# An AdaLN layer: key sums turned unmodulated, a re-ordered middle stage, and another order of the first loads and gates

## The chip, the cores and the metric

The kernel runs on one core of one Trainium2 chip. The metric is the device time of one execution in microseconds (us); a kernel's time is the median of its runs. The engines are TensorE (PE), VectorE (DVE), ScalarE (ACT), GpSimd (POOL) and SyncE (SP, which starts transfers here); each runs its own program in order and waits for others on semaphores.

## What is computed

One AdaLN layer on x of [2, 2048, 256] in float32: six modulation vectors per batch from c, linear attention with 16 heads on the modulated layer norm, and then, on a second modulated norm, a feed-forward net (256 to 1024 to 256) whose one expert of eight is chosen per batch.

```python
sa, ca, ga, sb, cb, gb = (silu(c) @ wmod).reshape(2, 6, 1, 256)   # by batch
ga, gb = (sign(g) * maximum(abs(g), 0.25) for g in (ga, gb))
h = layernorm(x) * (1 + ca) + sa
q, k, v = h @ W_qkv;  q, k = rope(q), rope(k)
qf, kf = elu(q / 4) + 1, elu(k) + 1
kv, ksum = einsum('bhtd,bhtv->bhdv', kf, v), kf.sum(tokens)
out = einsum('bhtd,bhdv->bhtv', qf, kv) / maximum(einsum('bhtd,bhd->bht', qf, ksum), 1e-6)
x = x + ga * (out @ W_out)
h = layernorm(x) * (1 + cb) + sb
e = argmax(h.mean(tokens) @ Wr + br)
x = x + gb * (relu(h @ W1[e] + b1[e]) @ W2[e] + b2[e])
```

## The kernel before

The tokens of a batch are worked in four chunks of 512 (NC = 4, four tiles of 128 tokens each). Batch 0 goes first, and parts of batch 1 are woven in. There is no scheduler: each of the five engines has one program written by hand, the order of its lines is the order of its work, and semaphores hold it. PSUM tiles are shared by name: psT takes transposes and hidden products, psG, psK and psQ the rest.

*Head.* SP and ACT load the constants; the modulation matrix comes in two pieces, a first one for shift and scale and the rest of 1 MB (CMODB), which stands behind x chunk 1 on SP. PE warms up on a zeroed tile (L1073), makes the modulation columns, the spread masks (L1190), the first turn, and the gate rows (gate_rows, L1088; shift and scale rows, L1078).

*Chunk loop.* For each chunk PE transposes the normalised xhat (turn(0, b, c), L1066; turn(1, b, c) is that of the second norm), ACT scales and shifts it (hfull) and rounds it to a high part (hhi, L542), POOL makes the low part (hlo, h_low L385). PE makes k and q as split products in three passes (L1034; chunk 0 of batch 0 in plain float32, L1110 and L1139). DVE multiplies with the rotary tables (k_products L776/777, q_products L754/755), POOL adds the halves (k_rope L406/407, q_rope L390/391), ACT makes the exponential and the relu (q_exp L566/567, k_exp L573), and DVE the feature (k_feature L784, q_feature L760). kth (L1156) then adds the transposed key features times [xhat, 1] to two halves of psG over the four chunks: 128 key dimensions by 256 columns, and a column of key sums. DVE also takes the norm statistics (L730/734) and the gates (gates, L818), and POOL makes reciprocal roots from the statistics (norm, L364 to L372); ACT or DVE normalise (L519).

*Middle stage, once a batch, behind the last kth.* v is never made: the sums are modulated, turned and sent through Wv and the gated W_out.

```python
L963 gsc = (rowmod scale + 1) * psG          # DVE, two halves
L968 hm = rowmod shift * ks + gsc            # DVE; ks are the key sums, copied by ACT
L1289 psK = transpose(hm)  ->  L659 hmT (ACT copy)  ->  L1302 psG = wv . hmT
L978 kvbd = psG * mask (DVE)  ->  L1315 psQ = kvbd . wout_g  ->  L668 kvw (ACT copy)
```

For each chunk c, den_product (L1171) multiplies q features with the key sums, den_scale (DVE, L834) takes the reciprocal rden, rden_spread (L1182) spreads it over 128 rows of psK, rden_wide (ACT, L580) copies it to tk, q_scale (POOL, L400; DVE for chunk 0) makes qs, and out_product (L1202) multiplies qs with kvw; residual (DVE) adds it to x. rden_spread(c) and den_product(c) share psK, so each waits for what the other's result is read by. In the middle stage of batch 0, turns and the first key product of batch 1 are woven in; in that of batch 1, the first hidden tiles.

*Expert stage.* hidden(t) makes a tile of the hidden layer in psT in three passes, with ACT's relu (L621) and DVE's split (L880/882), and project(t) multiplies it into psK or psQ (all L1034); hidden runs three tiles ahead. ACT rounds the weights (L605, w2_high L612), POOL multiplies w2 with the gate (L418) and makes the low parts (L412, w2_low L422). project(0) stands behind hidden(3).

## Time and profile before

| what | value |
|---|---|
| runs | 352.96, 353.60, 353.81 us; median 353.6 us |
| profiled execution | 352.47 us, span 350.7 us |
| granted TensorE clock, mean | 0.989 |
| PE busy | 333.4 us (95%), 2110 instructions |
| DVE busy | 249.9 us (71%), 410 |
| POOL busy | 175.7 us (50%), 180 |
| ACT busy | 161.0 us (46%), 280 |
| chain that ended last, by engine | PE 61%, DVE 13%, POOL 8%, ACT 7%, issue 6%, DMA 2% |

The span is what the profile sees of the program; the execution's own time is 1.8 us longer. Busy shares are over the whole span; the chain's shares say who was waited for. Matmuls in float32 are recorded as two passes each, so a product's count in the timeline is twice that in the program's order.

### The profile page before, as it was taken

Reading aid. Unit: us, or ns where it says so; the run is one execution under the profiler, and the core shown is the slowest. Engines: PE = TensorE matmul, PEld = TensorE weight load, DVE = VectorE, ACT = ScalarE, POOL = GpSimd, SP = SyncE. Lnnn points to the kernel's source line nnn. Section 1 sums busy time; section 2 is a strip of 40 time slices with the busy share of each in tenths; the row PEclk is TensorE's granted clock in tenths of the full one; section 3 lists DMA queues with packets and bytes.
Section 4 is the critical chain, followed back from the end, with each engine's and each line's share of the span. In section 5 each row is a group of like instructions: output and inputs, shape, how many; then the busy total and the mean of one; then the engine's idle time right before and its main releaser. Section 6 shows DMA issues by size and latency. Waiting matters only on the chain.

```text
span 350.7 us, 5538 instructions
## 1 busy us (share of the span) xinstructions
PE 333.4 (95%) x2110; PEld 289.8 (83%) x2110; DVE 249.9 (71%) x410; ACT 161.0 (46%) x280; POOL 175.7 (50%) x180
## 2 busy tenths in 40 slices
PE   7999996899999898899999999999999999999996
PEld 4758795779888686688989899999999999999995
DVE  4586799979576866867899954747967896473442
ACT  1568745774768764425496422233433222222220
POOL 2457798479785954589999300014980830000000
PEclk9699999999999999999999999999999999999999
DMA  8990100000000016000000045101001001010011
GB/s 265 385 350 22 41 2 1 0 2 2 0 1 2 0 11 245 2 1 0 2 0 3 0 149 168 62 0 35 29 0 62 0 3 60 2 60 2 0 60 62
DMA packets 14620, 18.31 MB, mean 52 GB/s; under 512 B 1538, under 2 KB 12674, under 8 KB 14594
## 3 DMA queue, kind: packets, MB, share of 16 engines
q1 hardware_dynamic: 13794, 16.90, 14.3%
q10 hardware_dynamic: 800, 1.05, 0.9%
q8 instruction: 17, 0.28, 0.3%
q14 instruction: 9, 0.07, 0.1%
HBM read 13.76 MB, written 4.19 MB: 51 GB/s over the span
## 4 chain that ended last, share of the span: by engine, by line
PE 61%; DVE 13%; POOL 8%; ACT 7%; issue 6%; DMA 2%; SPq 1%; DVEq 0%; POOLq 0%; ACTq 0%
PE psT L1034 21%; PE psQ L1034 14%; PE psK L1034 13%; PE psQ L1202 4%; PE psG L1202 3%; DMA rawcat<-wmod 2%; PE psG L1156 2%; DVE a L880 2%; DVE qf L760 2%; ACT hhi L542 2%; ACT hfull L542 1%; POOL hlo L385 1%; PE psK L1110 1%; DVE stats L730 1%; ACT h2T L519 1%
## 5 line engine op out<-in xcount | busy, mean ns | idle before, releaser
L621 ACT ACTIVATE act<-psT,b1c 128x512 f32<-128x512 f32 x64 | 43.9, 687 | 112.1 <-PE psT L1034 81.5
L880 DVE CAST a_late<-act 128x512 fp32r<-128x512 f32 x32 | 17.1, 535 | 31.9 <-ACT act L621 31.9
L412 POOL TENSOR_TENSOR w1split<-rawcat,w1split 128x256 fp32r<-128x256 f32 x16 | 14.9, 938 | 46.3 <-ACT w1split L605 46.3
L1034 PE MATMUL psT<-h2hi_even,w1split 128*128 128x512 f32 x128 | 35.8, 401 | 0.0
L880 DVE CAST a<-act 128x512 fp32r<-128x512 f32 x32 | 22.5, 705 | 18.0 <-ACT act L621 17.9
L1034 PE MATMUL psT<-h2hi_odd,w1split 128*128 128x512 f32 x128 | 35.2, 397 | 0.0
L1156 PE MATMUL psG<-xhat,kf 128*128 128x257 f32 x128 | 29.6, 383 | 4.3 <-DVE kf L784 3.9
L882 DVE TENSOR_TENSOR a<-act,a 128x512 fp32r<-128x512 f32 x32 | 32.5, 1015 | 1.1
L1156 PEld LDWEIGHTS psG<-xhat,kf 128*128 128x128 f32 x128 | 23.8, 189 | 9.7 <-DVE kf L784 5.6
L882 DVE TENSOR_TENSOR a_late<-act,a_late 128x512 fp32r<-128x512 f32 x32 | 28.6, 893 | 1.1
L730 DVE BATCH_NORM_STATS2 stats<-xres 128x6 f32<-128x256 f32 x64 | 22.4, 412 | 4.4 <-DMA xres<-x 4.2
L431 POOL TENSOR_TENSOR xres<-xres,gb_b 128x1024 f32<-128x1024 f32 x8 | 21.0, 2660 | 8.9 <-DVE gb_b L874 8.9
L1034 PEld LDWEIGHTS psT<-h2hi_even,w1split 128*128 128x128 f32 x128 | 22.2, 190 | 3.0
L1034 PEld LDWEIGHTS psT<-h2hi_odd,w1split 128*128 128x128 f32 x128 | 22.0, 190 | 2.9
L1034 PE MATMUL psK<-w2hi,a 128*128 128x256 f32 x128 | 23.7, 283 | 0.0
L1034 PE MATMUL psK<-w2hi,a_late 128*128 128x256 f32 x128 | 23.6, 282 | 0.0
L1034 PE MATMUL psQ<-w2hi,a_late 128*128 128x256 f32 x128 | 23.6, 282 | 0.0
L1034 PE MATMUL psQ<-w2hi,a 128*128 128x256 f32 x128 | 23.6, 282 | 0.0
L1034 PEld LDWEIGHTS psK<-w2hi,a 128*128 128x128 f32 x128 | 20.9, 191 | 1.5 <-issue 0.3
L1034 PEld LDWEIGHTS psK<-w2hi,a_late 128*128 128x128 f32 x128 | 21.0, 191 | 1.3
L1034 PEld LDWEIGHTS psQ<-w2hi,a 128*128 128x128 f32 x128 | 20.9, 191 | 1.2
L1034 PEld LDWEIGHTS psQ<-w2hi,a_late 128*128 128x128 f32 x128 | 20.8, 191 | 1.2
(164 smaller groups left out, 849.8 us busy)
## 6 DMA issues: line engine op xcount, KB each, us to landing
rawcat<-w SPq DMA_DIRECT2D x4, 1024.0 KB, 6.3
xres<-x SPq DMA_DIRECT2D x7, 512.0 KB, 9.3
out<-xres SPq DMA_DIRECT2D x7, 512.0 KB, 2.9
rq<-ropeq SPq DMA_DIRECT2D x4, 512.0 KB, 10.3
rawcat<-wmod SPq DMA_DIRECT2D x1, 1024.0 KB, 8.5
xres<-x ACTq DMA_DIRECT2D x1, 512.0 KB, 3.5
rawcat<-wmod SPq DMA_DIRECT2D x1, 512.0 KB, 5.5
tq<-wqk ACTq DMA_DIRECT2D x1, 512.0 KB, 6.7
```

Of the source, the lines that this page charges most:

```text
L385: pool.tensor_tensor(hlo[j][:], hfull[j][:], hhi[j][:].bitcast(F32), ALU.subtract).then_inc(s_hlo, 1)
L412: pool.tensor_tensor(w1split[:, f, 1, :, :], w1raw[:, :, at], w1split[:, f, 0, :, :].bitcast(F32), ALU.subtract).then_inc(s_w1, 1)
L431: pool.tensor_tensor(v, v, gb_b2[:].unsqueeze(1).to_broadcast([P, TPC, D]), ALU.add).then_inc(s_xb, 1)
L542: last = act_e.activation(h[:, k, :], turn_ps(n, b, c)[:, k, :], ACT.Identity, bias=modcol[:, b, SA, k:k + 1], scale=modcol[:, b, CA, k:k ...
L621: act_e.activation(act[t % 2][:], psT[:, t % 2, :], ACT.Relu, bias=b1c[:, b, f:f + 1]).then_inc(s_act, 1)
L730: last = dve.bn_stats(stats[:, i, r, :], xres[:, b, TPC * c + r, :])
L760: dve.scalar_tensor_tensor(qf[:, :, toks(c)], uq[:], 1.0, tq[:], ALU.min, ALU.add).then_inc(s_qf, 1)
L880: dve.tensor_copy(ahi[t % RING], act[t % 2][:]).then_inc(s_ahi, 1)
L882: dve.tensor_tensor(alo[t % RING], act[t % 2][:], ahi[t % RING].bitcast(F32), ALU.subtract).then_inc(s_a, 1)
L1034: mm = pe.matmul(ps, lhs[k][a], rhs[k][r], start=first and j == 0, stop=last and j == len(passes) - 1, skip_group_check=shared)
L1156: mm = pe.matmul(psG[:, f, 0:D + 1], kf[c % 2][:, r, f * P:(f + 1) * P], xhat[c][:, r, :], start=(c == 0 and r == 0), stop=(c == NC - 1 an ...
L1202: mm = pe.matmul((psG, psQ)[c % 2][:, r // 2, (r % 2) * D:(r % 2 + 1) * D], qs[c % 2][:, f, r * P:(r + 1) * P], kvw[:, f, :], start=(f == ...
```

## The change

Key sums. kth is two columns wider: xhat now ends in the columns 0, 1, 0. Its sums are copied out of psG as they are (gkeep: half 0 by DVE, half 1 by ACT, the key sums with them), transposed, and the scale 1 + ca is applied per row in two ACT copies to hmT. The shift is a third term of the wv product: wvsa, the shift vectors through Wv, is made once in shift_through_wv on PE and copied by DVE; ksrow, a row of key sums beside a row of zeros, comes from two more transposes of gkeep. The shift and scale rows, their four ACT copies and the four DVE passes of gsc and hm go.

Banks. The kvw product goes to a bank of psG instead of psQ; rden_spread(0, 1) goes to psQ; the masks to psG.

Order. The gate matrix of attention is a load of its own (CGATE, 256 KB) ahead of x chunk 1; the rest (768 KB) follows rk. The first turn comes ahead of the masks on PE and its modulation ahead of their copies on ACT; turn(0,0,1) ahead of gate_rows(1). On DVE gates(0) goes behind the first key products, gates(1) from chunk 2 to chunk 1. Statistics, norms and normalisation of chunks 1 to 3 of batch 1 go into the middle stage of batch 0. In both middle stages both den products come ahead of the wv product and rden_spread(1) ahead of den_product(2). For batch 1, q_rope(1,3) moves behind q_scale(1) on POOL, q_exp(1,3) behind two relus on ACT, den_product(3) behind hidden(2) and rden_spread(3) behind out_product(2) on PE.

```diff
...
+        xhat = [sb(f"xhat{p}", [P, TPC, D + 3], at=att) for p in range(NC)]
...
-        hm = tk_flat[:, 512:1024].rearrange("p (f n) -> p f n", f=2)
+        gkeep = tk_flat[:, 0:2 * (D + 3)].rearrange("p (f n) -> p f n", f=2)
...
+            load(wmod_sb[:, :, 2 * D:3 * D], rows(wmod)[:, :, 2 * D:3 * D], CGATE)
             sp.dma_start(xres[:, 0, tiles(1), :], xv[0, :, tiles(1), :]).then_inc(s_x[1], 16)
-            load(wmod_sb[:, :, 2 * D:], rows(wmod)[:, :, 2 * D:], CMODB)
             load(rk[:], ropek, CRK)
+            load(wmod_sb[:, :, 3 * D:], rows(wmod)[:, :, 3 * D:], CMODB)
...
-                    if b + 1 < B and c == NC - 1:
-                        norm(0, b + 1, 1)
-                    if b + 1 < B and c == NC - 1:
-                        norm(0, b + 1, 2)
-                    q_rope(b, c)
+                    if (b, c) != (B - 1, NC - 1):
+                        q_rope(b, c)
...
-                    h_low(b + 1, 0)
+                    norm(0, b + 1, 1)
+                else:
+                    q_rope(b, NC - 1)
                 q_scale(b, 2)
                 if b + 1 < B:
-                    norm(0, b + 1, 3)
+                    h_low(b + 1, 0)
+                    norm(0, b + 1, 2)
                 norm(1, b, 0)
                 q_scale(b, 3)
                 if b == B - 1:
                     w2_low(0, 0)
                 if b + 1 < B:
                     norm(1, b, 1)
+                    norm(0, b + 1, 3)
...
                 act_e.wait_ge(s_G, b * KP + KP)
+                act_e.activation(gkeep[:, 1, :], psG[:, 1, 0:D + 3], ACT.Copy).then_inc(s_Hm[1], 1)
                 if b >= 1:
...
-                    last = act_e.activation(ks_bd[:, f, :], mh[:], ACT.Copy, scale=ks[:, f:f + 1])
+                    last = act_e.activation(ks_bd[:, f, :], mh[:], ACT.Copy, scale=gkeep[:, f, D + 1:D + 2])
...
+            modulate(0, 0, 0)
             spread_masks()
-            modulate(0, 0, 0)
...
+                act_e.wait_ge(s_HT, b + 1)
+                for k in range(KD):
+                    last = act_e.activation(hmT[:, k, :], psK[:, 1, k * D:(k + 1) * D], ACT.Copy,
+                                            scale=modcol[:, b, CA, k:k + 1])
+                last.then_inc(s_HTe, 1)
...
-                    normalise_first(b + 1, 2)
+                    q_exp(b, NC - 1)
...
-                act_e.activation(kvw[:].rearrange("p f n -> p (f n)"), psQ[:, 1, :], ACT.Copy).then_inc(s_kvwe, 1)
-                q_exp(b, NC - 1)
+                act_e.activation(kvw[:].rearrange("p f n -> p (f n)"), psG[:, 1, :], ACT.Copy).then_inc(s_kvwe, 1)
                 rden_wide(b, 1)
                 if b == B - 1:
                     relu(0)
+                    relu(1)
+                    q_exp(b, NC - 1)
                 else:
                     modulate(0, b + 1, 0)
                 rden_wide(b, 2)
-                if b == B - 1:
-                    relu(1)
+                if b + 1 < B:
+                    normalise_first(b + 1, 1)
                 rden_wide(b, 3)
                 if b + 1 < B:
-                    normalise_first(b + 1, 3)
+                    normalise_first(b + 1, 2)
...
                     normalise(b, 1)
                     modulate(0, b + 1, 1)
                     modulate(1, b, 0)
+                    normalise_first(b + 1, 3)
                     modulate(1, b, 1)
...
+                if n == 1:
+                    dve.tensor_copy(wvsa[:], psT[0:B, 1, 0:D]).then_inc(s_wvsa, 1)
...
-            gate_parts()
-            gates(0)
...
+                    if (b, c) == (0, 0):
+                        gate_parts()
+                        gates(0)
                     if c == NC - 1 and b == 0:
-                        norm_stats(0, b + 1, 1)
                         mod_columns(1)
                     if (b, c) == (B - 1, NC - 1):
                         h2_split(0)
-                    if c == NC - 1:
                         k_feature(b, c)
-                    if (b, c) == (B - 1, NC - 1):
                         h2_low(0)
-                    elif c >= 1:
+                    if c >= 1:
                         q_feature(b, c - 1)
-                    if b + 1 < B and c == NC - 1:
-                        norm_stats(0, b + 1, 2)
-                    if c < NC - 1:
+                    if (b, c) == (0, NC - 1):
+                        k_feature(b, c)
+                    if (b, c) != (B - 1, NC - 1):
                         q_products(b, c)
-                    if c == 2 and b == 0:
+                    if c == 1 and b == 0:
                         gates(1)
...
-                dve.wait_ge(s_ks, b + 1)
-                for f in range(2):
-                    last = dve.scalar_tensor_tensor(gsc[:, f, :], rowmod[:, b, 1, :], 1.0, psG[:, f, 0:D],
-                                                    ALU.add, ALU.mult)
-                last.then_inc(s_gsc, 1)
-                dve.wait_ge(s_gsc, b + 1)
-                for f in range(2):
-                    last = dve.scalar_tensor_tensor(hm[:, f, :], rowmod[:, b, 0, :], ks[:, f:f + 1], gsc[:, f, :],
-                                                    ALU.mult, ALU.add)
-                last.then_inc(s_Hm, 1)
+                dve.tensor_copy(gkeep[:, 0, :], psG[:, 0, 0:D + 3]).then_inc(s_Hm[0], 1)
+                dve.wait_ge(s_HT, b + 1)
+                dve.tensor_copy(ksrow[:, :, :], psG[0:B, 1, D:2 * D].rearrange("p (f n) -> p f n", f=2)).then_inc(s_ksr, 1)
...
                 if b == B - 1:
-                    q_feature(b, NC - 2)
-                q_products(b, NC - 1)
+                    den_scale(b, 1)
...
                 q_scale(b)
-                den_scale(b, 1)
+                if b + 1 < B:
+                    norm_stats(0, b + 1, 1)
+                else:
+                    q_products(b, NC - 1)
...
-                    norm_stats(0, b + 1, NC - 1)
+                    norm_stats(0, b + 1, 2)
...
+                    norm_stats(0, b + 1, NC - 1)
...
+            den_scale(B - 1, 3)
...
+            def shift_through_wv():
+
+                pe.wait_ge(s_modcol, 1)
+                pe.wait_ge(s_const[CWV], 16)
                 for k in range(KD):
-                    mm = pe.matmul(psG[:, 0, :], sTb[:, k, :], wmod_sb[:, k, 0:2 * D], start=(k == 0),
-                                   stop=(k == KD - 1))
-                mm.then_inc(s_rows, 1)
+                    pe.matmul(psT[0:B, 1, 0:D], modcol[:, :, SA, k], wv_sb[:, k, :], start=(k == 0),
+                              stop=(k == KD - 1))
...
-                pe.wait_ge(s_const[CMODB], 16)
+                pe.wait_ge(s_const[(CGATE, CMODB)[g]], 16)
...
-                            mm = pe.matmul(psG[:, f, 0:D + 1], kf[c % 2][:, r, f * P:(f + 1) * P], xhat[c][:, r, :],
+                            mm = pe.matmul(psG[:, f, 0:D + 3], kf[c % 2][:, r, f * P:(f + 1) * P], xhat[c][:, r, :],
...
+                if c == 1 and b + 1 < B:
+                    pe.wait_ge(s_qm, b * NC + NC)
+                elif c >= 1:
                     pe.wait_ge(s_qs, b * NC + 1)
-                elif c >= 2:
+                if c >= 2:
                     pe.wait_ge(s_rw, b * (NC - 1) + c - 1)
...
+            pe.wait_ge(s_const[CEYE], 16)
+            turn(0, 0, 0)
             spread_masks()
-            turn(0, 0, 0)
...
                     if (b, c) not in EARLY:
                         k_product(b, c)
+                        if c + 1 < NC:
+                            turn(0, b, c + 1)
                         if (b, c) == (0, 0):
                             gate_rows(1)
-                        if c + 1 < NC:
...
-                        mm = pe.transpose(psK[:, 1, k * D + f * P:k * D + (f + 1) * P], hm[:, f, k * P:(k + 1) * P],
-                                          ident[:])
+                        pe.transpose(psK[:, 1, k * D + f * P:k * D + (f + 1) * P], gkeep[:, f, k * P:(k + 1) * P],
+                                     ident[:])
+                for f in range(2):
+                    mm = pe.transpose(psG[0:B, 1, D + f * P:D + (f + 1) * P], gkeep[:, f, D + 1 - b:D + 3 - b],
+                                      ident[:])
                 mm.then_inc(s_HT, 1)
-
+                den_product(b, 0)
+                den_product(b, 1)
...
+                    at = slice(h * (P // 2), (h + 1) * (P // 2))
                     for k in range(KD):
-                        mm = pe.matmul(psG[:, 1, h * P:(h + 1) * P], wv_sb[:, k, h * P:(h + 1) * P],
-                                       hmT_halves[:, k, :, h * (P // 2):(h + 1) * (P // 2)],
-                                       start=(k == 0), stop=(k == KD - 1))
+                        pe.matmul(psG[:, 1, h * P:(h + 1) * P], wv_sb[:, k, h * P:(h + 1) * P],
+                                  hmT_halves[:, k, :, at], start=(k == 0), stop=False)
+                    mm = pe.matmul(psG[:, 1, h * P:(h + 1) * P], wvsa[:, h * P:(h + 1) * P], ksrow[:, :, at],
+                                   start=False, stop=True)
...
                 rden_spread(b, 0)
-                if b == B - 1:
-                    den_product(b, 1)
...
-                        mm = pe.matmul(psQ[h * (P // 2):(h + 1) * (P // 2), 1, f * D:(f + 1) * D], kvbd[:, h, f, :],
...
+                rden_spread(b, 1)
                 den_product(b, 2)
-                rden_spread(b, 1)
...
-                den_product(b, 3)
+                if b + 1 < B:
+                    den_product(b, 3)
                 out_product(b, 1)
-                rden_spread(b, 3)
                 if b == B - 1:
                     hidden(2)
+                    den_product(b, 3)
+                else:
+                    rden_spread(b, 3)
                 out_product(b, 2)
+                if b == B - 1:
+                    rden_spread(b, 3)
...
```

On PE, the head from the modulation columns to the second chunk's first product; xhat0 and xhat1 are chunks 0 and 1, qf and rawcat hold the operands of the gate rows, mh the mask. Before:

```order
L1046 MATMUL psQ<-sT,rawcat 128x2 x8
L1190 MATMUL psK<-ident,mh 32x128 x4
L1066 MATMUL psT<-ident,xhat0 128x128 x8
L1088 MATMUL psG<-rawcat,qf 128x256 x2
L1110 MATMUL psK<-tq,hfull0 128x256 x8
L1088 MATMUL psG<-rawcat,qf 128x256 x2
L1066 MATMUL psT<-ident,xhat1 128x128 x8
```

and now:

```order
L1042 MATMUL psQ<-sT,rawcat 128x2 x8
L1062 MATMUL psT<-ident,xhat0 128x128 x8
L1188 MATMUL psG<-ident,mh 32x128 x4
L1085 MATMUL psG<-rawcat,qf 128x256 x2
L1106 MATMUL psK<-tq,hfull0 128x256 x8
L1062 MATMUL psT<-ident,xhat1 128x128 x8
L1085 MATMUL psG<-rawcat,qf 128x256 x2
```

The first turn has passed the masks, and the second turn the second gate rows.

On PE, the middle stage of batch 1 from the first output product (qs0, qs1 are the scaled q of even and odd chunks; psK from uk and spread is rden_spread, psK from qf and ks_bd den_product, psT hidden, psK from w2hi project(0)). Before:

```order
L1202 MATMUL psG<-kvw,qs0 128x256 x8
L1182 MATMUL psK<-uk,spread 128x128 x4
L1171 MATMUL psK<-qf,ks_bd 32x128 x8
L1202 MATMUL psQ<-kvw,qs1 128x256 x8
L1182 MATMUL psK<-uk,spread 128x128 x4
L1034 MATMUL psT<-h2hi_even,w1split 128x512 x4
L1034 MATMUL psT<-h2lo_even,w1split 128x512 x2
L1202 MATMUL psG<-kvw,qs0 128x256 x8
L1034 MATMUL psT<-h2hi_even,w1split 128x512 x4
L1034 MATMUL psT<-h2lo_even,w1split 128x512 x2
L1034 MATMUL psK<-w2hi,a0 128x256 x2
```

and now:

```order
L1202 MATMUL psG<-kvw,qs0 128x256 x8
L1180 MATMUL psK<-uk,spread 128x128 x4
L1202 MATMUL psQ<-kvw,qs1 128x256 x8
L1030 MATMUL psT<-h2hi_even,w1split 128x512 x4
L1030 MATMUL psT<-h2lo_even,w1split 128x512 x2
L1167 MATMUL psK<-qf,ks_bd 32x128 x8
L1202 MATMUL psG<-kvw,qs0 128x256 x8
L1180 MATMUL psK<-uk,spread 128x128 x4
L1030 MATMUL psT<-h2hi_even,w1split 128x512 x4
L1030 MATMUL psT<-h2lo_even,w1split 128x512 x2
L1030 MATMUL psK<-w2hi,a0 128x256 x2
```

The last den product has moved behind hidden(2), and the last spread behind the third output product, next to hidden(3) and project(0).

## Rows read from the trace of the kernel before

**Rows 1.** Windows: stretch, us, PE PEld DVE ACT POOL (x), PEclk, DMA share, GB/s.

```profile
170.00:200.00 30.00, 29.91 (x201) 26.91 (x201) 29.55 (x36) 19.38 (x41) 25.27 (x23) 1.00 0.00 1
```

**Rows 2.** Timeline, PE, head: start us, us, engine line operation [idle before <- releaser].

```profile
11.93 2.05 PE L1088 MATMUL psG<-rawcat,qf 128*128 128x256 f32 x4 [0.73 <-DMA rawcat<-wmod]
...
18.05 1.03 PE L1088 MATMUL psG<-rawcat,qf 128*128 128x256 f32 x4
...
18.91 1.04 PE L1066 MATMUL psT<-ident,xhat 128*128 128x128 f32 x8
```

**Rows 3.** Windows, PE alone, head.

```profile
5.00:8.50 3.50, 2.88 (x19) 1.00 1.05 359
8.50:9.00 0.50, 0.50 (x10) 0.60 1.05 350
15.30:15.60 0.30, 0.30 (x2) 0.80 1.02 369
```

**Rows 4.** Timeline, DVE and PE, chunks 2 and 3 of batch 0.

```profile
41.35 1.51 DVE L784 SCALAR_TENSOR_TENSOR kf<-uk,tk 128x1024 f32<-128x1024 f32 x1 [2.40 <-ACT tk L573]
...
50.03 2.39 DVE L818 SCALAR_TENSOR_TENSOR gate<-qf 64x512 f32<-64x512 f32 x2
...
55.44 3.74 PE L1156 MATMUL psG<-xhat,kf 128*128 128x257 f32 x16 [1.37 <-DVE kf L784]
...
60.50 3.74 PE L1156 MATMUL psG<-xhat,kf 128*128 128x257 f32 x16 [1.32 <-DVE kf L784]
```

**Rows 5.** Chain that ended last, both middle stages: start us, us, what.

```profile
77.85 0.57 PE psK L1171 x16
...
151.42 2.33 POOL qs L400
...
157.51 0.89 PE psK L1182 x8
...
159.80 3.45 PE psG L1202 x16
```

**Rows 6.** Timeline, first middle stage.

```profile
64.07 1.04 PE L1066 MATMUL psT<-ident,xhat 128*128 128x128 f32 x8
...
66.30 0.66 PE L1289 MATMUL psK<-ident,tk 128*128 128x128 f32 x4 [0.59 <-DVE tk L968]
...
67.65 1.16 PE L1302 MATMUL psG<-uk,wv_sb 128*128 128x128 f32 x8
...
70.03 1.08 PE L1315 MATMUL psQ<-wout_g,uk 128*64 128x256 f32 x8 [0.33 <-DVE uk L978]
...
73.34 3.62 PE L1202 MATMUL psG<-kvw,qs 128*128 128x256 f32 x16
...
74.83 2.92 POOL L400 TENSOR_TENSOR qs<-qf,tk 128x1024 f32<-128x1024 f32 x1 [2.60 <-ACT tk L580]
...
105.68 3.71 PE L1156 MATMUL psG<-xhat,kf 128*128 128x257 f32 x16 [0.33 <-ACT hhi L542]
```

**Rows 7.** Timeline, middle stage of batch 1.

```profile
137.19 1.28 PE L1034 MATMUL psT<-h2hi_even,w1split 128*128 128x512 f32 x4
...
144.50 1.27 POOL L390 TENSOR_TENSOR tq<-tq,uq 128x512 f32<-128x512 f32 x1 [6.99 <-DVE uq L755]
...
147.04 1.06 ACT L566 ACTIVATE uq<-tq 128x1024 f32<-128x1024 f32 x1 [0.50 <-POOL tq L391]
...
148.12 3.62 PE L1202 MATMUL psG<-kvw,qs 128*128 128x256 f32 x16
...
158.44 0.60 ACT L580 ACTIVATE tk<-psK 128x512 f32<-128x512 f32 x1 [4.60 <-PE psK L1182]
...
162.52 0.42 ACT L612 ACTIVATE w2hi<-rawcat 128x256 fp32r<-128x256 f32 x1 [0.24 <-POOL qs L400]
...
163.01 0.74 POOL L422 TENSOR_TENSOR w2lo<-rawcat,w2hi 128x256 fp32r<-128x256 f32 x1 [0.53 <-ACT w2hi L612]
...
164.46 0.40 PE L1034 MATMUL psK<-w2hi,a 128*128 128x256 f32 x2
```

88 lines of the change are left out of this document (37 added, 51 removed).

## The prediction

> **What bounds the kernel now.** I read the busy time by stretches first, then the chain of work that ended last, then the timeline around every place where TensorE (PE) stands still. From 170 to 200 us PE is busy for 29.91 of 30.00 us and VectorE (DVE) for 29.55 [rows 1]; the chain runs on PE from there to the end. So the two feed-forward halves cannot get shorter: what the change brings or costs is decided before project(0), the first product of the experts' second layer, by how early PE gets there. Ahead of it PE stands still in short waits of 0.3 to 1.4 us, and runs one stretch at half clock. The reader should therefore follow one number, by how much PE is ahead of the kernel before, from place to place.
>
> **The head.** gate_rows(0) waits 0.73 us for the big gate load and takes 2.05 us for four passes, where the same four take 1.03 at 18.05 [rows 2]: the granted clock is 1.00 up to 8.50, falls to 0.50 in the half microsecond after it (mean 0.60) and rises between 15.30 and 15.60 (mean 0.80) [rows 3], that is from 2.4 to 1.2 GHz and back. With a load of its own, of 256 KB ahead of x chunk 1 instead of 1 MB behind it, gate_rows(0) starts as soon as the turn and the masks are through, about 0.5 us sooner. The work that this brings forward is still at half clock, so 0.3 us is left when the clock is back. Then turn(0,0,1) goes ahead of gate_rows(1): it started 18.91 - 18.05 = 0.86 us later for that product [rows 2]. ScalarE (ACT), GpSimd (POOL) and then everything in the first chunk hang on this turn. **+1.15 us** (0.3 if the load comes no sooner and half the turn is lost again to DVE; 2.6 in the first rival). Nothing is gained from the shift and scale rows that go (two products on PE, four copies on ACT): PE then waits for the low part of h anyway. x chunk 1 lands some 0.7 us later (256 KB more ahead of it) and its statistics with it; its normalised form is still ready before the turn needs it. Extra memsets delay the warm-up by some 0.2 us, which ends in a wait for the first load.
>
> **Third chunk of batch 0.** gates(1), 2.39 us on DVE at 50.03, stood between the key products and the key feature of chunk 2 [rows 4]. Moved to chunk 1 it falls where DVE idles 2.40 us for ACT [rows 4], so it costs nothing there; if that cover were gone it would cost up to its 2.39. The feature for chunk 2 comes early and PE's wait of 1.37 us ahead of kth(0,2) goes [rows 4]. Against it stands shift_through_wv on PE: two products of 256 columns, four passes of sixteen that take 3.45 in the output product [rows 5], 0.87 us. **+0.5** (0 to 1.4). For kth(0,3) the statistics of batch 1 leave DVE's list, the key products start when the last ones end, and the wait of 1.32 us goes [rows 4]. **+1.3** (0.6 to 1.5). The kth products are two columns wider, 259 for 257, and 64 of them add 0.2 us on PE: **-0.2**.
>
> **First middle stage.** Before, PE goes from the turn at 64.07 to the first output product at 73.34, 9.27 us, with a wait of 0.59 for the modulated sums (two DVE passes behind an ACT copy) and den and q products of DVE in between [rows 6]. Now one DVE copy and one ACT copy run under the turn, the q products are done earlier, and PE's list is: turn 1.0, six transposes 0.65, two den products 1.15, the wv product 1.35, spread 0.9, kvw 1.0, spread 0.95, den 0.6, in all 7.6 us. The wv product is twelve passes where 67.65 shows eight in 1.16, and kvw has 1.08 at 70.03 [rows 6]; den and spread have 0.57 and 0.89 in the chain's rows [rows 5]. The scaled ACT copies replace a plain one and lie under the den products. **+1.7** (0 to 2.0). From the output product to kth(1,0) the kernel before needs 105.68 - 73.34 = 32.34 us [rows 6]. The same work follows, but POOL now holds three norm chains between its scalings, normalise_first(1,3) sits ahead of the second ACT modulation of batch 0, and the statistics of the last chunk stand on DVE ahead of residual(0,2), so turn(0,1,1) waits for it about 0.95 us. My walk ends at 32.5: **-0.2** (-1.9 to +0.8).
>
> **Last middle stage.** From hidden(0) at 137.19 to the first output product at 148.12 it is 10.93 us [rows 7]. The same list as above, with two hidden tiles at 1.4 (from 158.40, where the spread ends, to 159.80 [rows 5]) and a wait of 0.45 for q_scale(0), which now has to be through before the second spread, gives 10.2: **+0.7** (0 to 1.2).
>
> Then a **new wait**. Before, spread(3) at 157.51 stands ahead of hidden(2) and the third output product [rows 5]. ACT widens it at 158.44, POOL scales q with it, ACT makes w2hi at 162.52 and POOL w2lo at 163.01, and PE arrives at project(0) only at 164.46 [rows 7]: all of it is covered by hidden(2), the output product of 3.45 [rows 5] and hidden(3). In the changed order spread(3) comes after that product, as den(3) had to wait for the q feature, whose rotation moved behind q_scale(1) on POOL. From the first output product: 3.45, spread 0.9, second output product 3.6, hidden(2) 1.45, den 0.6 make 10.0. The other engines take: q_scale(1) until 2.55, two rotation halves of 1.27 each, the two exponentials of which the first is 1.06 [rows 7], the widening, q_scale(2), until 10.25. So PE waits 0.3, then output 3.4 and spread 0.9 end at 14.6. Behind it lie, in series, the widening 0.60, q_scale(3) 2.33, w2hi 0.42, w2lo 0.74 [rows 5, 7] and four semaphores of some 0.08: project(0) at 19.05. PE alone would be there at 16.0. Before it was 164.46 - 148.12 = 16.34. **-2.7** (0 if PE has cover that I don't see, -4.0 if the scalings stretch as at 74.83, 2.92 for 2.33 [rows 5, 6]). Behind the waiting project(0) stand the last output product and every later tile; DVE's residual(3) waits for that product as it did before.
>
> **The sum.** 1.15 + 0.5 + 1.3 - 0.2 + 1.7 - 0.2 + 0.7 - 2.7 = 2.25 us less. The profiled execution took 352.47 us for a span of 350.7, so it would come to 350.2; it stands 1.1 below the median of the three runs, 353.6, and against that median I predict **351.3 us**.
>
> **Rivals.**
> *The clock is back one stretch earlier.* Now the turn, the masks and gate_rows(0) follow each other from 9.2 us without a gap, where before PE stood still ahead of 11.93 [rows 2]. If that lifts the clock at about 12 us instead of 15.4, gate_rows(0) takes half as long, the first key product starts with its operand at 12.9 and the turn moves by 2.55 instead of 1.15: 349.9 us. Against it: in the low stretch before, the transposes alone did not lift it; it rose only after gate rows and key products [rows 2, 3]. The Trainium skill (TensorE: Matmul & The Clock Gate, Part 4: PE-mode transpose) says that transposes do not count as PE work for the clock in the way that matmuls do. By that rule the clock stays low until 15.4 as before; the low clock after the transposes here agrees.
>
> *No new wait at project(0).* If the chain behind spread(3) is covered after all, 2.7 comes back: 348.6 us. For it speaks only that ACT and POOL have little else there; against it the series of rows above.
>
> *The lead is eaten in the first middle stage.* The norm chains and q_scale share POOL, and ACT waits for the last norm before it can modulate chunk 1. If that chain, not PE, ends last from the start, the 1.7 and the 0.7 do not come: 353.7 us, no difference. Before, ACT idled for POOL's norms right there, which speaks for it; that POOL gets there earlier speaks against.
>
> *The new wait costs the clock* (slower). While PE waits for w2lo it stands still for about three microseconds. If the clock falls there as it did after 8.50, for as long as until 15.4, half of 6.8 us is lost, 3.4 us, in a part that PE bounds; and if the scalings on the way run at 2.92 as at 74.83 [rows 6], two of them add 1.2: 355.9, and 354.7 with the clock alone. It decides as soon as both together cost more than 2.25. For it: at the head the clock fell after 3.5 us in which PE was busy for 2.88 [rows 3]. Against it: it is 1.00 from 170 to 200 [rows 1], and the products behind the two waits of 1.3 us take 3.74 both times [rows 4]. The Trainium skill (TensorE: Matmul & The Clock Gate, section Why this matters for your kernels) warns that idle gaps between bursts of matmuls send the clock back to its lower level. By that rule this rival is the likelier the longer the gap; the rows here show no gap of that length once the clock is up.
>
> **How the numbers follow.** Chances: forecast 0.50, clock earlier 0.13, no new wait 0.07, lead eaten 0.17, clock lost 0.13. A measurement of this kernel tells about 0.3% from no change, 1.06 us, so faster means under 352.5 and slower over 354.7. The first three cases are faster: 0.70. The eaten lead is no difference: 0.17. The lost clock is slower: 0.13. The range goes from 348.6, the case without the new wait, to 354.5, which leaves out the lost clock and the lower end of the unknown costs. The forecast's own range is 349.5 to 352.8.
>
> **What would show it.** In the profile of the changed kernel: turn(0,0,1) at about 17.8 us; no wait of kth(0,2) and kth(0,3) for the key feature; the first output product 7.6 us after the turn that opens the middle stage; and a PE wait of about 2.7 to 3 us just ahead of project(0), ended by w2lo of POOL. The prediction is wrong if that last wait is missing or twice as long, if kth(1,0) is not some 4.3 us earlier than before, or if the granted clock falls anywhere after 16 us.

## The result: slower, with a new wait ahead of project(0)

The changed kernel takes 355.63 us (median of 6 runs, 354.36 to 357.04) against 353.14 for the kernel before: ratio 1.0089, interval 1.0062 to 1.0116 (ratio and interval are worked out from all runs of both kernels; the quotient of the two medians is 1.0071). The forecast was 351.3, faster than before, and its range ended at 354.5. The profiled execution took 354.36 us, span 352.5, at a mean granted clock of 0.995; it is the shortest of the six. The others have 0.990 (355.24, 355.30, 355.97) and 0.986 (356.40, 357.04).

The one number to follow is PE's lead over the kernel before, in us, taken from the starts in the two timelines; the forecast lead is the prediction's terms added up to that place:

| place | before | after | lead | forecast lead |
|---|---|---|---|---|
| turn(0,0,1) | 18.91 | 15.97 | 2.94 | 1.15 |
| turn that opens the first middle stage | 64.07 | 61.83 | 2.24 | 2.75 |
| first output product of batch 0 | 73.34 | 70.34 | 3.00 | 4.45 |
| kth(1,0) | 105.68 | 102.87 | 2.81 | 4.25 |
| hidden(0) | 137.19 | 134.37 | 2.82 | 4.25 |
| first output product of batch 1 | 148.12 | 145.40 | 2.72 | 4.95 |
| project(0) | 164.46 | 165.39 | -0.93 | 2.25 |
| span | 350.7 | 352.5 | -1.8 | 2.25 |

The timeline of the changed kernel, PE alone, head and chunks of batch 0 (columns as in [rows 2]):

```profile
9.18 1.06 PE L1062 MATMUL psT<-ident,xhat 128*128 128x128 f32 x8
...
10.53 1.13 PE L1085 MATMUL psG<-rawcat,qf 128*128 128x256 f32 x4
...
15.97 1.09 PE L1062 MATMUL psT<-ident,xhat 128*128 128x128 f32 x8 [0.40 <-ACT xhat L535]
...
22.43 0.50 PE L1030 MATMUL psK<-wqk_hi,hhi 128*128 128x256 f32 x2 [1.07 <-POOL hlo L389]
...
27.06 0.74 PE L1030 MATMUL psQ<-hhi,wqk_hi 128*128 128x512 f32 x2 [0.62 <-DVE uq L754]
...
29.98 3.67 PE L1152 MATMUL psG<-xhat,kf 128*128 128x259 f32 x16
...
41.95 3.77 PE L1152 MATMUL psG<-xhat,kf 128*128 128x259 f32 x16 [0.97 <-DVE kf L783]
...
54.18 5.42 PE L1152 MATMUL psG<-xhat,kf 128*128 128x259 f32 x24
```

The first turn and the gate rows run at full speed here (1.06 and 1.13 against 1.97 and 2.05 before): the clock did not fall at the head of this execution. The waits for the key feature ahead of kth(0,2) and kth(0,3) [rows 4] have shrunk to 0.39 in all (ahead of the second half of kth(0,3), at 59.98). Three new ones stand ahead of them: 1.07 for h's low part, 0.62 for DVE's q products, 0.97 for the key feature of chunk 1.

Middle stages and project(0), PE alone:

```profile
61.83 1.04 PE L1062 MATMUL psT<-ident,xhat 128*128 128x128 f32 x8
...
64.46 0.71 PE L1308 MATMUL psG<-uk,wv_sb 128*128 128x128 f32 x4
65.10 0.48 PE L1310 MATMUL psG<-ksrow,wvsa 2*128 2x128 f32 x2
65.52 0.71 PE L1308 MATMUL psG<-uk,wv_sb 128*128 128x128 f32 x4
66.16 0.48 PE L1310 MATMUL psG<-ksrow,wvsa 2*128 2x128 f32 x2
66.57 1.16 PE L1180 MATMUL psK<-uk,spread 128*128 128x128 f32 x8
...
70.34 3.72 PE L1202 MATMUL psG<-kvw,qs 128*128 128x256 f32 x16
...
145.40 3.72 PE L1202 MATMUL psG<-kvw,qs 128*128 128x256 f32 x16
...
165.39 0.77 PE L1030 MATMUL psK<-w2hi,a 128*128 128x256 f32 x2 [3.38 <-POOL w2lo L426]
```

Where the last wait comes from stands in the chain of work that ended last, from 151 us on (start us, us, what; short pieces of issue left out):

```profile
151.41 1.04 ACT tq L572
152.45 0.49 ACT tk L585
...
153.01 2.94 POOL qs L404
...
156.00 3.72 PE psG L1202 x16
159.72 0.91 PE psK L1180 x8
...
160.65 0.61 ACT tk L585
...
161.33 2.37 POOL qs L404
...
163.72 0.43 ACT w2hi L609
...
164.22 1.08 POOL w2lo L426
```

This is the predicted series, a little longer: q_scale(2) stretched to 2.94, the third output product, the late spread, the widening, q_scale(3), w2hi, w2lo stretched to 1.08. In [rows 5] the chain of the same stretch ran on PE from 157.51.

The granted clock around the wait (windows: stretch, us, PE busy with its count, clock as a share of full speed, DMA share, GB/s; some stretches are left out):

```profile
162.00:163.00 1.00, 0.01 (x1) 1.00 0.00 0
164.00:164.50 0.50, 0.00 (x0) 1.00 0.00 0
164.50:165.00 0.50, 0.00 (x0) 0.85 0.00 0
165.00:165.40 0.40, 0.01 (x1) 0.50 0.00 0
166.00:167.00 1.00, 1.00 (x6) 0.50 0.07 16
168.00:169.00 1.00, 1.00 (x6) 0.87 0.00 0
```

PE stood still from 162, the clock fell to 0.50 before work came, and rose again after 168: project(0) ran at half clock, and the last output product started at 168.09, 2.20 behind the kernel before (165.89). Of these 2.20, 0.93 were there at project(0), so another 1.27 us were lost behind the wait.

### The profile page after: what moved, and what is told of

Its sections match the earlier page's. It is cut to its first block, busy times and chain, and to the rows that moved or that the text cites. A ratio compares the mean times of both kernels' runs of the same rounds, so it can differ in the third digit from the quotient of the medians.

```text
span 352.5 us, 5568 instructions
## 1 busy us (share of the span) xinstructions
PE 335.8 (95%) x2122; PEld 291.4 (83%) x2122; DVE 249.5 (71%) x407; ACT 159.5 (45%) x278; POOL 176.9 (50%) x184
## 4 chain that ended last, share of the span: by engine, by line
PE 63%; POOL 14%; ACT 10%; DVE 9%; issue 3%; DVEq 0%; ACTq 0%; POOLq 0%
PE psT L1030 25%; PE psK L1030 13%; PE psQ L1030 13%; POOL qs L404 4%; PE psG L1152 2%; DVE kf L783 2%; ACT h2T L524 2%; PE psG L1069 2%; POOL tk L410 1%; ACT h2T L551 1%; POOL hlo L389 1%; DVE qf L759 1%; PE psK L1180 1%; POOL tq L395 1%; POOL tk L411 1%
## 5 line engine op out<-in xcount | busy, mean ns | idle before, releaser
L1152 PE MATMUL psG<-xhat,kf 128*128 128x259 f32 x128 | 29.7, 384 | 2.7 <-DVE kf L783 2.4
L881 DVE TENSOR_TENSOR a<-act,a 128x512 fp32r<-128x512 f32 x32 | 31.5, 985 | 1.1
L881 DVE TENSOR_TENSOR a_late<-act,a_late 128x512 fp32r<-128x512 f32 x32 | 27.8, 868 | 1.1
L1030 PE MATMUL psK<-w2hi,a 128*128 128x256 f32 x128 | 24.8, 292 | 3.4 <-POOL w2lo L426 3.4
L1030 PEld LDWEIGHTS psK<-w2hi,a 128*128 128x128 f32 x128 | 21.8, 199 | 5.0 <-DVE a L881 3.8
L404 POOL TENSOR_TENSOR qs<-qf,tk 128x1024 f32<-128x1024 f32 x6 | 14.8, 2464 | 15.1 <-ACT tk L585 15.1
```

What stands on the lines that cost most here:

```text
L404: pool.tensor_tensor(qs[c % 2][:], qf[:, :, toks(c)], rwide[c % 2].unsqueeze(1).to_broadcast([P, 2, CH]), ALU.mult).then_inc(s_qs, 1)
L881: dve.tensor_tensor(alo[t % RING], act[t % 2][:], ahi[t % RING].bitcast(F32), ALU.subtract).then_inc(s_a, 1)
L1030: mm = pe.matmul(ps, lhs[k][a], rhs[k][r], start=first and j == 0, stop=last and j == len(passes) - 1, skip_group_check=shared)
L1152: mm = pe.matmul(psG[:, f, 0:D + 3], kf[c % 2][:, r, f * P:(f + 1) * P], xhat[c][:, r, :], start=(c == 0 and r == 0), stop=(c == NC - 1 an ...
```

## The experiments

My theory after the result: the late spread makes the wait, and the wait with the clock behind it turns a gain into a loss. The main rival: the lead would have been lost anyway, since DVE or POOL sets the start of the expert stage. Times are medians. The runs came in three series, each on a chip of its own, and each ratio is to the kernel before in the same series; its medians there were 353.45, 352.43 and 351.71 us. Code shown is shortened, with comments added.

**The late order undone** (e3_order_back). In the changed kernel, chunk 3 of batch 1 goes back to the old order on four engines.

```diff
+                    q_rope(b, c)                      # POOL, chunk loop, (1, 3) too
                     for f in range(LEAD):
                         w2_gate(0, f)
                 q_scale(b, 1)
-                    q_rope(b, NC - 1)
...
+                    q_exp(b, NC - 1)                  # ACT, b = 1
                 rden_wide(b, 1)
                     relu(0)
...
                     den_scale(b, 1)
+                    q_products(b, NC - 1)             # DVE, b = 1, ahead of the kv mask
...
+                den_product(b, 3)                     # PE
                 out_product(b, 1)
+                rden_spread(b, 3)
                     hidden(2)
-                    den_product(b, 3)
                 out_product(b, 2)
-                    rden_spread(b, 3)
```

> The changed kernel with the last chunk of batch 1 put back as before: rotation in POOL's loop, products ahead of the kv mask on DVE, exponentials ahead of the wide copies on ACT, den_product(3) ahead of the second output product and rden_spread(3) ahead of hidden(2). Theory: project(0) no longer waits, the 2.7 us that PE is ahead at the first output product are kept, the clock stays up: project(0) at about 162 us, time 350.3 to 351, ratio 0.993. Rival A (putting it back brings back the older waits of den and q products in the stage): only 1.5 us of the lead are kept, 352, ratio 0.997. Rival B (w2lo or DVE's split of the hidden tiles is late anyway): 353 or more, ratio 1.000.

Measured: 350.76 us, ratio 0.9938 (0.9914 to 0.9963). The theory holds. In its profile (one with low clock at the head, so that project(0) is at 164.25 and not at 162) PE goes from the output product to project(0) without the wait:

```profile
147.45 3.72 PE L1200 MATMUL psG<-kvw,qs 128*128 128x256 f32 x16
...
153.57 3.72 PE L1200 MATMUL psQ<-kvw,qs 128*128 128x256 f32 x16 [0.94 <-POOL qs L404]
...
164.25 0.40 PE L1028 MATMUL psK<-w2hi,a 128*128 128x256 f32 x2
```

That is 16.80 us, against 19.99 in the changed kernel and 16.34 before. All the rest of the change together is worth 0.62%, 2.2 us (2.7 by the medians). This version beats both kernels.

**The late spread alone, in the kernel before** (the wait on DVE that protects its operand is not shown).

```diff
-                rden_spread(b, 3)
                 if b == B - 1: hidden(2)
                 out_product(b, 2)
+                rden_spread(b, 3)              # b = 1; b = 0 as it was
```

> The kernel before with one edit: for batch 1 rden_spread(3) goes behind the third output product on PE (with the wait on DVE that protects its operand). Theory (a late spread alone makes the loss): PE waits about 3.5 us for w2lo ahead of project(0), the clock falls behind the wait, and the time rises by 3.5 plus 1.3 to 3.4 us: 358 to 360, ratio 1.014 to 1.020. Rival A (the wait costs, the clock nothing): 356.6, ratio 1.010. Rival B (the wait is hidden in the kernel before, the loss comes from other parts of the change): 353.1, ratio 1.000.

Measured: 356.35 us, ratio 1.0086 (1.0057 to 1.0116), rival A's case, whose 1.010 lies in the interval: the wait alone makes the loss. Its profile:

```profile
168.70 0.47 PE L1036 MATMUL psK<-w2hi,a 128*128 128x256 f32 x2 [3.03 <-POOL w2lo L422]
```

From the first output product to project(0) it takes 168.70 - 149.15 = 19.55 us, against 16.34 before. The clock stayed at 1.00 there; of the six runs four have a mean clock of 0.990, as before, and two 0.985 and 0.981, which are no slower than the others (354.87 and 356.36).

**The changed kernel again.**

> The changed kernel once more, unedited, to see which parts of its time differ between executions. In its first profile the clock did not fall at the head (the kernel before lost it from 8.5 to 15.4 us) and fell for 3.5 us behind the wait at project(0). Theory: the head loses the clock in most executions (mean clock 0.990, or 0.986 where it falls at project(0) too), the wait at project(0) of 3.4 us is there in all of them; median 355.5, ratio 1.006 to 1.010. Rival: the first profile is the rule, the clock falls behind the wait in most executions and the spread of 354.4 to 357.0 comes from how long it stays low there; then this profile shows no low clock at the head and a longer one at project(0).

Measured: 355.30 us, ratio 1.0105 (1.0076 to 1.0134), as the theory has it but for a ratio just over its bound. The wait at project(0) is the same, 3.39 us, and this time the clock did not fall behind it:

```profile
163.00:165.00 2.00, 0.00 (x0) 1.00 0.00 0
165.00:166.00 1.00, 0.07 (x1) 1.00 0.00 0
166.00:168.00 2.00, 2.00 (x15) 1.00 0.03 8
```

(windows as above). So the loss of the wait's length is in both profiles, the loss of the clock in one. The head was at half clock in the second, but only from about 10.7 to 14 us. From turn(0,0,1) to the end of the span the first takes 352.5 - 15.97 = 336.5 us, the second 352.1 - 16.57 = 335.5, so the clock behind the wait costs some 1 us where it falls.

**Another order at the end.**

```diff
                 if t == LEAD:
+                    out_product(B - 1, NC - 1)     # ahead of project(0), was behind it
                 project(t - LEAD)
```

> The changed kernel with one edit: the last output product goes ahead of project(0), so that PE has 3.5 us of work between q_scale(3) and w2lo. In the changed kernel's profile PE waits 3.38 us for w2lo from 162.0 us and its clock then stands at 0.50 until about 168. Theory (the wait at project(0) and the low clock behind it are the loss): PE waits only about 1.7 us, for q_scale(3), the clock stays at 1.00, the next hidden tile starts at about 168.8 us instead of 171.4, and the time is 2.7 us or more below the changed kernel, 352.9 or less, ratio 0.999 or less. Rival A (the wait alone costs, the clock nothing): 1.7 us less, 353.9, ratio 1.002. Rival B (another chain, on DVE or POOL, sets the expert stage's start anyway): no gain, 355.6, ratio 1.009.

Measured: 355.00 us, ratio 1.0065 (1.0041 to 1.0089), less than the theory asked for. PE's waits from 165 us on (engine line <- what, us in total, times, longest):

```profile
PE psK L1030 <- POOL w2lo L426: 2.6, 2, 1.6
PE psQ L1202 <- POOL qs L404: 1.7, 1, 1.7
```

The wait of 3.4 became 1.7, as expected, and two new ones, 2.6 in all, appear for the next low parts: POOL was 9.53 of 10 us busy from 170 to 180. POOL's low parts of the second weights begin only behind q_scale(3), so a late q_scale(3) was not repaired by PE's order. That is rival B: POOL bounds here, once its work starts late. From turn(0,0,1) to the end of the span this profile takes 354.8 - 18.06 = 336.7 us, no less than the changed kernel's.

**The wait filled.**

```diff
                     hidden(t)
+                if t == LEAD:
+                    pe.wait_ge(s_x2, (B - 1) * NC + 2)
+                    for n in range(15):            # 7 in the second try
+                        pe.matmul(psQ[:, 0, 0:D], kvw[:, 0, 0:P], kvw[:, 0, :], start=True, stop=True)
                 project(t - LEAD)
```

> The changed kernel with 15 extra products (kvw by kvw into a free bank, 30 passes, about 3.2 us, results overwritten) on PE between hidden(3) and project(0): the wait is filled with work and nothing else moves. Theory (the low clock behind the wait is a loss of its own): the clock stays at 1.00, project(0) starts at 165.4 us as before and the next hidden tile at 170.1 instead of 171.4; the time falls by 1.3 us, to 354.3, and by more if other executions lose more than the profiled one; no run shows a mean clock of 0.986. Rival A (the clock costs nothing, or the slower executions come from the head): time 355.6 as before, ratio 1.009. Rival B (PE needed the time for something else): slower than 355.6.

Measured: 357.68 us, ratio 1.0120. I had sized the fill wrongly: 30 passes took 6.64 us, not 3.2, and pushed project(0) back, so this run says nothing of the clock. With 7 products:

> The changed kernel with the wait at project(0) filled by 7 extra products, 14 passes of 0.216 us = 3.0 us (15 products, 30 passes, took 6.64 us in the earlier run and pushed project(0) back). Theory (the wait costs its length, the low clock behind it a little in some executions): project(0) starts where it does without the fill, no low clock behind it, median lower than that of the changed kernel in the same call by 0.3 to 1.3 us. Rival A (the clock behind the wait is a main loss): lower by 2 us or more. Rival B (the clock there costs nothing): the same within 0.3 us.

Measured: 354.09 us, ratio 1.0073 (1.0045 to 1.0100), 1.2 below the changed kernel in the same series by medians, 0.8 by means, with none of seven runs below 0.990. That is in the theory's range. The profile shows why: project(0) starts 19.99 us after the output product, as without the fill, the clock stays at 1.00, and from turn(0,0,1) to the end of the span it takes 353.4 - 17.75 = 335.7 us, like the unfilled kernel where the clock did not fall. So the fill gives back what the clock cost, no more; the intervals overlap, and its size in the median is not settled.

How often the clock falls behind the wait can be estimated from the mean clocks. Of the versions with the new head and without a long wait 56 of 91 runs have 0.993 or more, and none less than 0.988. Of the twelve runs of the changed kernel two have 0.995, seven 0.990 and three 0.986. If the head goes alike in both, the clock falls behind the wait in most executions. This is an estimate, as a mean does not show where the clock was lost.

**The head alone, in the kernel before** (loads, first turns, masks, ACT's first copies; gates(0) behind the first q products):

> The kernel before with the head of the change alone: the gate load of 256 KB split off ahead of x chunk 1, the rest of it behind rk, the first turn ahead of the masks, masks in psG, their copies behind the first modulation, turn(0,0,1) ahead of gate_rows(1), gates(0) behind the first q products. Theory: turn(0,0,1) comes 0.9 us earlier at low clock and 2.9 us earlier in the executions in which the clock does not fall (some 3 of 6); of it some 0.5 us arrive at the first middle stage; time 352.5, ratio 0.996 to 0.998. Rival A (the whole lead arrives): 351, ratio 0.993. Rival B (the gates behind the products on DVE give all of it back): 353.5, ratio 1.000.

Measured: 351.27 us, ratio 0.9984 (0.9961 to 1.0007). In its profile turn(0,0,1) is at 16.58, 2.33 earlier than in [rows 2], and the turn that opens the middle stage at 62.94, 1.13 earlier: half of it is lost in chunks 0 and 1, as the theory has it. The interval holds the theory's ratios and rival B's, so the time alone does not decide between them.

**The gates' places**, on the kernel with the old late order. First gates(1) back in chunk 2 (e7_gates1_back):

```diff
-                    if c == 1 and b == 0:
+                    if c == 2 and b == 0:
                         gates(1)
```

> e3_order_back with gates(1) back at chunk 2 of batch 0, as in the kernel before. The forecast had it free at chunk 1 and worth 1.37 us at chunk 2. Theory (DVE is full in both chunks, the move only shifts the wait): PE's wait of about 1 us ahead of kth(0,1) goes, one of 1.0 to 1.6 us comes back ahead of kth(0,2); from turn(0,0,1) to the turn that opens the middle stage it is 45.9 us in e3_order_back, and here within 0.5 us of that; time 350.5 to 351.2, ratio 0.994. Rival (the forecast's sizes): the stretch is 1.4 us longer, time 352, ratio 0.998.

Then gates(0) further back (e8_gates0_later):

```diff
-                    if (b, c) == (0, 0): gate_parts(); gates(0)     # behind k_products
                     q_products(b, c)
+                    if (b, c) == (0, 0): gate_parts(); gates(0)
```

> e3_order_back with gate_parts and gates(0) behind the first q products on DVE instead of between the key products and them. In e3_order_back the two passes of gates(0) take 3.44 us there, against 1.38 in the kernel before, and the q products behind them come late: PE waits for them ahead of q_product(0,1). Theory: that wait of 0.6 us goes, kth(0,0) comes 0.2 to 0.8 us sooner after turn(0,0,1), where it is 13.65 us in e3_order_back; the time falls by at most 0.5 us, ratio 0.992 to 0.994. Rival (the passes stretch there as well and the first key feature comes late instead): kth(0,0) waits for it, nothing is gained.

Both edits (e11_gates_both):

> e3_order_back with both edits of the two kernels above: gates(1) back at chunk 2, gates(0) behind the first q products. Theory: from turn(0,0,1) to the turn that opens the middle stage 45.2 to 45.7 us instead of 45.9; time 350.0 to 351.0, ratio 0.992 to 0.995. Rival (both moves matter as forecast): 1 us or more away from e3_order_back in either direction.

Measured: 351.90 (ratio 0.9999, 0.9973 to 1.0024), 350.40 (0.9958, 0.9936 to 0.9980) and 353.03 us (1.0008, 0.9984 to 1.0033). From turn(0,0,1) to the opening turn the three profiles need 47.28, 45.81 and 47.11 us, against 45.87 with neither edit. So gates(1) in chunk 1 is worth 1.4 us, beyond my theory's 0.5. gates(0) behind the q products gains nothing, which is the rival: PE then waits 0.52 us for the key feature ahead of kth(0,0). The stretches of PE, start to start, in us:

| from the place before to | before | changed | old late order | the same, gates(1) in chunk 2 |
|---|---|---|---|---|
| kth(0,0), from turn(0,0,1) | 13.02 | 14.01 | 13.65 | 13.64 |
| kth(0,1) | 10.99 | 11.97 | 12.34 | 11.42 |
| kth(0,2) | 12.52 | 12.23 | 12.22 | 12.54 |
| the opening turn | 8.63 | 7.65 | 7.66 | 9.68 |

The 1.4 us are the forecast's 1.37 only by luck. In chunk 1 the gates are not free, they cost 12.34 - 11.42 = 0.92; ahead of kth(0,2) their going saves 0.32; the other 2.02 come behind kth(0,2). With gates(1) in chunk 2 that last stretch takes 9.68, longer than the 8.63 before, although batch 1's statistics have left DVE's list there too: the forecast's gain at kth(0,3), put down to the statistics, hangs on the gates' move.

**No third term** (the shift is left out of v), on the kernel with the old late order:

```diff
-                    mm = pe.matmul(psG[...], wvsa[...], ksrow[:, :, at], start=False, stop=True)
```

> The changed kernel with the last chunk's order put back (e3_order_back), and without the shift's third term in the wv product: the shift is left out of v, the rest is computed. In e3_order_back the two products of two rows take 0.41 us each start to start, where the forecast had 0.36 us for both together. Theory: each middle stage is 0.8 us shorter from its opening turn or hidden tile to the first output product (8.5 to 7.7, 11.1 to 10.3 us), and the time falls by 1.0 to 1.6 us against e3_order_back's 350.76, to 349.4, ratio 0.990. Rival (DVE or ACT, not PE, sets the first output product in one or both stages): 0 to 0.5 us, ratio 0.993.

Measured: 349.31 us, ratio 0.9924 (0.9903 to 0.9945). In the first middle stage the opening turn is at 62.60 and the output product at 70.03, 7.43 us where the third term needed 8.51: the wv sum takes 1.04 us on PE without it (65.23 to 66.27), 2.11 with it in the changed kernel. In the last stage it is 134.07 to 145.14, 11.07 us, the same as with it, the rival's case in that stage. There DVE's den, q and mask passes end last: PE waits 1.45 us for the mask pass.

**The middle alone** (e12_middle_alone): the kernel with both gate edits, and the head of the kernel before.

> e11_gates_both with the head of the kernel before: loads, masks, turns, gates(0) and ACT's first copies as there. What is left of the change are the unmodulated key sums, the statistics and norms moved into the middle stage, and the order of both middle stages except the last chunk of batch 1. Theory (head and middle add up): turn(0,0,1) at 18.9 us or later, low clock at the head in every execution (0.990), 0.8 us gained to the first output product and 0.3 to 1 us at kth(0,3), shift_through_wv pays 0.95: time 352.4 to 353.0, ratio 0.996 to 1.000. Rival (the middle stages alone make e3_order_back's gain): 351, ratio 0.994.

Measured: 355.71 us, ratio 1.0096 (1.0061 to 1.0131), slower than either bound. Its profile shows a cost that neither had put down:

```profile
25.54 0.50 PE L1026 MATMUL psK<-wqk_hi,hhi 128*128 128x256 f32 x2 [1.94 <-POOL hlo L388]
```

and the windows of PE there:

```profile
24.00:25.00 1.00, 0.00 (x0) 1.00 1.09 344
25.00:26.00 1.00, 0.46 (x3) 1.00 1.04 328
26.00:27.00 1.00, 1.00 (x8) 0.55 0.18 59
27.00:29.00 2.00, 2.00 (x11) 0.50 0.03 8
29.00:30.00 1.00, 1.00 (x8) 0.74 0.00 0
```

The shift and scale rows that the change takes away ran for 1.88 us just here in the kernel before. Without them PE waits, and behind the wait the clock fell for some 3 us; five of the six runs have a mean clock of 0.985 or 0.986. Another 1.06 us are lost behind kth(0,2), where PE needs 9.69 us as in the run with gates(1) in chunk 2. The theory that head and middle add up falls: alone in the kernel before, the head is worth 0.2%, not clear of nothing; with the middle in place it is worth 0.9% (1.0096 against 1.0008 for the same kernel with the new head). The rival, that the middle stages alone make the gain, falls too.

## Why the prediction was wrong, step by step

**New wait: mechanism right, size too small.** The forecast had a loss of 2.7 us against the kernel before, 19.05 from the output product to project(0); it took 19.99, a loss of 3.65. The lower end named, scalings stretched as at 74.83, is what happened to q_scale(2), 2.94 for 2.33, and, unforeseen, to w2lo, 1.08 for 0.74. The late spread in the kernel before shows the cause apart from all else.

**The clock behind the wait: a rival at 0.13 that should have weighed more.** The first profile shows it as described, only shorter, 1.27 us instead of 3.4; the second does not. The rival gave 354.7 to 355.9, and the median of 355.63 lies in that by luck: its sum had 3.4 us for the clock, and more of the gap to the forecast is in the chunks and the two middle stages below. In how many executions it fell is only estimated, above. The Trainium skill (TensorE: Matmul & The Clock Gate, section Why this matters for your kernels) warns of idle gaps between bursts; the trace agrees in one of the two profiled executions with the same gap.

**Chunks 0 to 3: the step that failed.** The terms +0.5, +1.3 and -0.2 stood for 1.6 us gained; from turn(0,0,1) to the opening turn the change loses 0.70 (45.86 us for 45.16). From kth(0,1) to the opening turn it did gain 1.27 of the 1.6. But chunks 0 and 1, which I had at nothing, lost 0.99 and 0.98. For chunk 1, "it costs nothing there" was the wrong sentence: I compared the gates' length with an idle gap of 2.40 and took every length as fixed. The move of gates(0) into chunk 0 has no term in the sum at all. DVE's timeline of the changed kernel:

```profile
20.86 3.76 DVE L817 SCALAR_TENSOR_TENSOR gate<-qf 64x512 f32<-64x512 f32 x2
24.65 1.23 DVE L753 TENSOR_TENSOR tq<-psQ,rq 128x1024 f32<-128x1024 f32 x1
...
37.08 2.57 DVE L817 SCALAR_TENSOR_TENSOR gate<-qf 64x512 f32<-64x512 f32 x2
39.68 2.21 DVE L783 SCALAR_TENSOR_TENSOR kf<-uk,tk 128x1024 f32<-128x1024 f32 x1
```

and POOL's beside them:

```profile
20.02 2.35 POOL L389 TENSOR_TENSOR hlo<-hfull,hhi 128x1024 fp32r<-128x1024 f32 x1 [0.82 <-ACT hhi L547]
22.33 1.75 POOL L410 TENSOR_TENSOR tk<-tk,uk 128x512 f32<-128x512 f32 x1
...
37.34 1.76 POOL L394 TENSOR_TENSOR tq<-tq,uq 128x512 f32<-128x512 f32 x1
39.06 1.76 POOL L395 TENSOR_TENSOR tq<-tq,uq 128x512 f32<-128x512 f32 x1
```

In the run with the old head (e12_middle_alone) the two passes of gates(0) take 1.38 us; POOL stood idle for 4.06 us until 23.13 (DVE and POOL):

```profile
20.78 1.38 DVE L815 SCALAR_TENSOR_TENSOR gate<-qf 64x512 f32<-64x512 f32 x2
...
23.13 2.36 POOL L388 TENSOR_TENSOR hlo<-hfull,hhi 128x1024 fp32r<-128x1024 f32 x1 [4.06 <-ACT hhi L543]
```

Beside POOL they take 3.76 in the changed kernel. The key feature takes 2.21 where it took 1.51 [rows 4], and 1.51 already had POOL beside its start; with POOL idle when it starts it takes 1.19 (at 54.20 before). So the 2.39 of gates(1) [rows 4] was a length beside a busy POOL too. In chunk 0 the q products come late behind the long gates, and 0.87 of the 0.99 is lost between the next turn and the q product, with PE's wait of 0.62. In chunk 1 the feature starts 0.28 later after kth(0,0) than before and takes 0.70 longer. POOL's own passes stretch as well, 1.75 where a 128x512 pass takes 1.30 (L406 at 25.22 before). The Trainium skill (SBUF — State Buffer, section Who interferes with whom) says that a DVE instruction with two inputs in SBUF contends with a GpSimd instruction that reads SBUF. The trace agrees: gates and feature have two such inputs and stretch, q and k products have one (the other is in PSUM) and keep their 1.2 us. By that rule the gates should be moved to where POOL rests. No run here did that with the new head, so what it would bring is not shown.

**Nothing is gained from the rows that go: true, but they were cover.** The rows stood in PE's wait for h's low part, 1.07 us here, 1.94 with the old head. In the first profile their going costs next to no time, since the key product starts 6.46 us after turn(0,0,1), against 6.41 before; with the old head the clock fell behind the wait.

**The head: right where the clock fell as before, more in other executions.** I gave 1.15 us; profiles with the low clock up to 15 us have 0.85 to 1.2 (turn at 18.06 to 17.73). The first profile has 2.94, since the clock did not fall, and four others 2.1 to 2.35 (turn at 16.81 to 16.57), with the low clock only from about 10.5 to 14 us. The rival had it back at about 12, which no profile shows; a shorter low clock is still its reason for a larger lead. Of the 91 runs counted above 56 have a mean clock of 0.993 to 1.000, of the 70 runs of the kernel before in the three series two. It is worth some 1.5 us when it happens, as the runs with the old late order show (350.14 to 350.79 us at 0.994 and 0.995, 351.64 to 352.03 at 0.990).

**First middle stage: +0.76 for +1.7.** The third term was mis-sized: two products of two rows take 0.83 us on PE from start to start (65.10 to 65.52, 66.16 to 66.57) and make the wv sum 1.07 longer (2.11 for 1.04), where the forecast had some 0.36 in all; without it the stage is 7.43, near the forecast's 7.6. **Last stage: -0.10 for +0.7**, since DVE ends last there. From the output product to kth(1,0) the walk said 32.5 and it took 32.53.

The sum, term by term, gains in us:

| term | forecast | first profile |
|---|---|---|
| head | 1.15 | 2.94 |
| chunks 0 to 3 | 1.6 | -0.70 |
| first middle stage | 1.7 | 0.76 |
| from there to kth(1,0) | -0.2 | -0.19 |
| kth(1,0) to hidden(0) | 0 | 0.01 |
| last middle stage | 0.7 | -0.10 |
| new wait | -2.7 | -3.65 |
| clock behind the wait | 0 | -1.27 |
| behind it, not followed | 0 | 0.4 |
| all | 2.25 | -1.8 |

The largest miss is in the chunks, 2.3 us. The head's larger gain, which the forecast did not have, hides 1.8 of the misses in this execution. Two of the prediction's own signs of being wrong came: kth(1,0) is 2.81 us earlier than before and not 4.3, and the clock fell after 16 us, at about 164.9.

Left open: what decides in which executions the clock falls, at the head and behind the wait; and why runs of the kernel before differ by up to 3 us at the same mean clock (350.64 and 353.81 at 0.990 in one series).

## What to carry to other kernels

Work moved into an idle gap is not free merely because the gap is long enough: look at what runs on the neighbouring engine there, and take the duration from a row with that neighbour busy. A wait is priced by the whole series behind its last releaser, also by what the slow engine still has to do after it: moving PE's order could not repair what POOL began late. Work without use can be cover: before taking it away, see which wait stands behind it. And a profile is one execution: set its mean clock beside those of the other runs before you size a loss by it.

## What the runs showed of the hardware

The same wait of 3.4 us left the clock at 1.00 in one execution and at 0.50 for about 3.4 us in another (from 164.85 to 168.26, worked out from the windows); behind one of 1.94 us it was low too, in the profile and, by their mean clock, in four of the other five runs. The two passes of gates(0) on DVE, 64x512 each, took 1.38 us in the three profiles in which POOL was idle and 3.26 to 4.51 beside POOL's passes in the other eleven. A product that contracts over two rows takes no less per pass than one over 128: two passes 0.42 us from start to start, four passes of 128 rows 0.64. The Trainium skill (TensorE: Matmul & The Clock Gate, section Why this matters for your kernels) says that a single product over 32 rows takes the same time as one over 128, and the trace agrees, with two rows.
